# Gated cross-attention: the order of two splits of x at the end of the first group

## The edit

On VectorE, in `first_slots`, the split of x of batch 1 (of group 2) goes from behind `finish(0, 1)` to ahead of `add_pair(0, 2)`. On ScalarE, the cast of x of batch 2 goes from behind `tanh(0, 2)` to ahead of it. Nothing else changes.

```diff
@@ ScalarE, first group
             split_xt(2, 0, 1, 1)
             seed_delta(0, 1)
             square(0, 1)
+            split_xt(2, 0, 2, 1)
             tanh(0, 2)
-            split_xt(2, 0, 2, 1)
             square(0, 2)
             split_xt(2, 0, 3, 1)
             tanh(0, 3)
@@ VectorE, first_slots
                 fuse(0, 1, 0, 1)
                 finish(0, 0, stores=False)
                 split_xt(2, 0, 0)
+                split_xt(2, 0, 1)
                 add_pair(0, 2)
                 finish(0, 1, stores=False)
-                split_xt(2, 0, 1)
                 weigh(0, 2)
                 fuse(0, 2, 0, 1)
                 split_xt(2, 0, 2)
```

## The computation

```python
memory_proj = einsum('bme,de->bmd', memory, W_mem)
scores = einsum('bnd,bmd->bnm', x, memory_proj) / sqrt(512)
attn = softmax(scores, axis=-1)
memory_context = einsum('bnm,bmd->bnd', attn, memory_proj)
gate = sigmoid(einsum('bnf,df->bnd', concatenate([x, memory_context], -1), W_gate) + b_gate)
fused = x + gate * memory_context
out = fused * rsqrt(mean(square(fused)) + 1e-6) * norm_w
```

## Baseline

| | before |
|---|---|
| median of 3 runs | 257.59 us |
| profiled execution: time, span | 257.73 us, 255.9 us |
| TensorE matmul busy | 248.8 us (97%) |
| VectorE busy | 197.2 us (77%) |
| ScalarE busy | 119.0 us (46%) |
| mean granted TensorE clock | 0.992 |
| share of TensorE in the chain that ended last | 91% |

### Profiler output for the unedited kernel

The page is one execution under the profiler, slowest core; times in us unless marked ns, Lnnn a source line. Parts: engine busy times, 40 slices in busy tenths (PEclk is TensorE's granted clock), DMA queues, the critical chain, the costliest instruction groups (busy, mean ns, idle before and its releaser), DMA issues.

```text
span 255.9 us, 3908 instructions
## 1 busy us (share of the span) xinstructions
PE 248.8 (97%) x1234; PEld 208.1 (81%) x1234; DVE 197.2 (77%) x382; ACT 119.0 (46%) x295; POOL 25.2 (10%) x71
## 2 busy tenths in 40 slices
PE   8999999999999999999999999999999999999990
PEld 4788888878888888888888888888888888888890
DVE  3779988887689848897688857898488876587485
ACT  3677644542536335463455436353435524353332
POOL 1000001210111101111012101111012100111121
PEclk9999999999999999999999999999999999999996
DMA  6999912426544182522824273431424251311022
GB/s 189 405 415 399 419 61 80 170 82 213 216 130 139 77 330 100 189 90 83 330 82 164 82 291 160 161 126 68 178 76 170 86 182 64 123 44 53 28 82 82
DMA packets 15997, 41.07 MB, mean 160 GB/s; under 512 B 1776, under 2 KB 5616, under 8 KB 14064
## 3 DMA queue, kind: packets, MB, share of 16 engines
q1 hardware_dynamic: 15840, 40.77, 43.0%
q10 hardware_dynamic: 144, 0.13, 0.1%
HBM read 30.67 MB, written 10.22 MB: 160 GB/s over the span
## 4 chain that ended last, share of the span: by engine, by line
PE 91%; DVE 3%; issue 3%; DMA 1%; ACT 1%; POOL 0%; POOLq 0%; DVEq 0%
PE ps_gate L821 7%; PE ps_gate L819 7%; PE ps_gate L826 7%; PE ps_gate L827 7%; PE ps_gate L825 7%; PE ps_gate L820 7%; PE ps L819 7%; PE ps L821 7%; PE ps L820 7%; PE ps L885 6%; PE ps L907 5%; PE ps_ctx L827 2%; PE ps_ctx L825 2%; PE ps_ctx L826 2%; PE ps_ctx L819 2%
## 5 line engine op out<-in xcount | busy, mean ns | idle before, releaser
L353 ACT ACTIVATE row<-row 128x512 f32<-128x512 f32 x31 | 19.6, 633 | 25.1 <-DVE row L600 20.4
L346 ACT ACTIVATE squares<-row 128x512 bf16<-128x512 f32 x31 | 19.6, 633 | 18.4 <-DVE row L636 18.4
L274 POOL TENSOR_TENSOR safe_sq<-mean_sq,eps 128x1 f32<-128x1 f32 x31 | 5.9, 190 | 221.0 <-ACT squares L346 221.0
L600 DVE TENSOR_TENSOR row<-ps_gate,e_sum 128x512 f32<-128x512 f32 x14 | 9.7, 692 | 23.2 <-PE ps_gate L821 23.2
L819 PE MATMUL ps_gate<-wx_hi,xt_hi 128*128 128x512 f32 (+1 forms) x68 | 26.8, 394 | 0.0
L821 PE MATMUL ps_gate<-wx_hi,xt_lo 128*128 128x512 f32 (+1 forms) x68 | 26.2, 385 | 0.0
L820 PE MATMUL ps_gate<-wx_lo,xt_hi 128*128 128x512 f32 (+1 forms) x68 | 26.0, 383 | 0.0
L644 DVE SCALAR_TENSOR_TENSOR result<-row,inv_rms,gain 128x512 f32<-128x512 f32 x31 | 23.1, 744 | 0.6 <-POOL inv_rms L277 0.6
L340 ACT COPY ps_ctx<-ps_gate 128x512 f32<-128x512 f32 x14 | 8.0, 570 | 33.1 <-PE ps_gate L827 33.1
L819 PE MATMUL ps<-xt_hi,w_hi 128*128 128x512 f32 x56 | 22.1, 394 | 0.4 <-DVE a_lo L498 0.4
L636 DVE SCALAR_TENSOR_TENSOR row<-row,x_rows 128x512 f32<-128x512 f32 x31 | 21.4, 691 | 1.0
(11 more groups left out here) (158 smaller groups left out, 577.6 us busy)
## 6 DMA issues: line engine op xcount, KB each, us to landing
x_rows<-x_dram SPq DMA_DIRECT2D x8, 1024.0 KB, 5.1
out_dram<-result SPq DMA_DIRECT2D x31, 256.0 KB, 2.0
xt_raw<-x_t_dram SPq DMA_DIRECT2D x7, 1024.0 KB, 7.7
mt<-mem_t_dram SPq DMA_DIRECT2D x8, 512.0 KB, 3.5
m<-mem_dram SPq DMA_DIRECT2D x8, 512.0 KB, 3.3
blocks_dram<-spare SPq DMA_DIRECT2D x7, 256.0 KB, 2.0
spare<-blocks_dram SPq DMA_DIRECT2D x28, 64.0 KB, 2.0
x_rows<-head_dram SPq DMA_DIRECT2D x4, 384.0 KB, 5.8
```

The lines of the kernel that those rows point to most:

```text
L346: act.activation(squares[:, b % 2], row[:, at], ACT.Square, scale=SCALE, accum_out=mean_sq[:, b:b + 1]).then_inc(sq_done, 1)
L353: act.activation(row[:, at], row[:, at], ACT.Tanh, scale=0.5).then_inc(tanh_done, 1)
```

## Forecast, written ahead of the run

TensorE, busy 97% of the span, was taken to bound the kernel, with one wait of note at the head of group 1. VectorE's half 0.54 to 0.61 us, ScalarE's nothing: 257.59 - 0.56 = 257.03 us, range 256.75 to 257.40.

## Timing with the edit

The kernel needs nearly the same time, 0.24% less.

| | before | after |
|---|---|---|
| median, 15 runs each | 257.53 us | 256.97 us |
| ratio, 95% interval | | 0.9976 (0.9969 to 0.9983) |
| profiled execution: time, span | 257.73, 255.9 us | 256.74, 254.9 us |
| TensorE matmul busy | 248.8 us | 248.4 us |
| VectorE / ScalarE busy | 197.2 / 119.0 us | 197.4 / 119.1 us |

A forecast was written before the change was run, and what follows sets the result against it.

The forecast's parts named there:

- The wait at the head of group 1 is the one that matters, and nothing later waits: TensorE at the head of group 1: its wait for the first a_lo loses 0.54 us, restart about 0.07; no later wait.
- The group that already has the new order shows where a_lo will be (5.70 us behind the addition): End of group 1, already in the new order: 5.70 us instead of 6.24, so a_lo done at 52.03, 0.54 us earlier.
- TensorE starts 0.15 us behind the end of a_lo: Head of group 1: TensorE starts at 52.18, when its own pace brings it there, so the wait goes, wholly or nearly.
- 0.54 to 0.61 us come off the TensorE stream: Head of group 1, from VectorE's earlier split: 0.54 to 0.61 us saved, reaching the end since nothing later waits.
- the forecast 0.56: Whole kernel: the 0.56 us subtracted from 257.59 to give 257.03 us.
- the larger term: TensorE stream at the head of group 1: the 0.54 to 0.61 us expected to come off.
- ScalarE's cast is worth nothing and costs nothing: ScalarE ahead of the tanh: a 0.6 us cast fits into 1.66 us idle, over before the tanh can start; no effect.
- The feared case: ScalarE's late cast holds up tanh, weighting and a_lo, 0.6 us beyond the old time: 257.9 us; chance of slower 0.05.

## Looking back

### Why the prediction was right, and where its size was off

The main cause: the batches are worked in groups of four, and at the head of group 1 TensorE stood for the first low part of A = attn * memory (a_lo) of group 1, which VectorE wrote late because a split of x for batch 1 stood behind the addition for batch 2, while VectorE had idled 1.56 us ahead of that addition. Moving the split into the idle time brought a_lo 0.48 us nearer to the addition (6.24 to 5.76 us) and shortened TensorE's step at this place from 0.76 to 0.29 us. With this move alone the kernel took 256.99 us. The whole change took it from 257.53 to 256.97 us, ratio 0.9976 (0.9969 to 0.9983).

- *The wait at the head of group 1 is the one that matters, and nothing later waits.* Right. From the first matmul behind the wait to the last matmul of the kernel it takes 197.14 us before and 197.07 after; over the kernel before, the kernel after and four variants it lies between 197.07 and 197.21 us. With a second split moved behind the addition TensorE's step grew by 0.59 us and the median by 0.62 us. What the table of waits does not show is a shorter delay at the head of group 6, the same in all six kernels: a step of 0.28 or 0.29 us and one of 0.31, against a pace of 0.23. The Trainium skill, page "TensorE: Matmul & The Clock Gate", section "The mechanism", says that matmuls start and end strictly in program order; the traces agree, as the stall that grew from 0.36 to 0.96 us came out whole at the end and no later matmul filled it.
- *The group that already has the new order shows where a_lo will be (5.70 us behind the addition).* Nearly right: 5.76 us. The difference is in one gap between two small operations just ahead of a_lo, a reduction and a subtraction: from start to start it is 0.52 us in group 1 after the change and 0.45 in group 2 before it. Groups 2 to 5, which the kernel runs in a loop, all have 0.45 or 0.46 us there in the kernel before; groups 0, 1 and 6, written out outside the loop, have 0.52 or 0.53. Why they differ stays open, but group 6 was the better model. Its rows in the kernel before have the distance (194.03 to 199.79, 5.76 us) and the steps of TensorE (0.28 and 0.31 us) that group 1 got by the change:

```profile
194.03 0.69 DVE L600 TENSOR_TENSOR row<-ps_gate,e_sum 128x512 f32<-128x512 f32 x1 [0.83 <-PE ps_gate L821]
...
199.79 0.41 DVE L498 TENSOR_TENSOR a_lo<-ps,a_hi 128x256 fp32r<-128x256 f32 x1
```

```profile
200.07 0.40 PE L821 MATMUL ps_gate<-wx_hi,xt_lo 128*128 128x512 f32 x1
200.35 0.47 PE L819 MATMUL ps<-xt_hi,w_hi 128*128 128x512 f32 x1
200.66 0.39 PE L820 MATMUL ps<-xt_lo,w_hi 128*128 128x512 f32 x1
```

- *TensorE starts 0.15 us behind the end of a_lo.* Right: 0.15 us in the kernels before and after, with either half alone and with two late splits (there a_lo ends at 52.86, the matmul starts at 53.01). The Trainium skill, page "Perfetto Trace Analysis", section "Tensor Engine Instruction (MATMUL, LD_WEIGHTS)", has the start in the profile as that of the operand fetch, after the wait for the semaphore; the constant 0.15 us is compatible with a fixed cost of passing the release on, and no run takes it apart.
- *0.54 to 0.61 us come off the TensorE stream.* This is the step that missed, by size. At the changed place it was 0.47 us: 0.06 us of delay stayed, from the 0.06 us that a_lo came later than foreseen, and the slower restart (0.07 us in the next step) stayed too. It shrinks when a_lo comes earlier still: with a further operation of VectorE cut to 32 of its 512 columns the step was 0.23 us, the next one 0.26 instead of 0.30. Over the stream from 11 us to the last matmul 0.54 us came off, but 0.07 of them lie in the 197 us behind this place, where the six kernels scatter by 0.14. The interval of the timing (0.44 to 0.80 us) holds the 0.47 as well as the forecast 0.56, so that the medians differ by exactly the forecast 0.56 is partly luck and no proof of the larger term.
- *ScalarE's cast is worth nothing and costs nothing.* Right: alone it gave 257.60 us, ratio 1.0002 (0.9990 to 1.0014), with the wait unchanged. The feared case, that the cast holds the tanh up, did not come: the tanh started 0.72 us behind the addition's start with the change, 0.73 without. Its price of 257.9 us does not follow from its own terms: an a_lo 0.6 us beyond the old time makes 257.59 + 0.6 = 258.2 us, and with a_lo that much later, by a second split behind the addition, the kernel took 258.15 us. VectorE's half alone gave 256.99 us, ratio 0.9987 (0.9977 to 0.9996), with the same place of a_lo as the whole change. A small share of the cast, of the order of 0.1%, is not excluded by the timing. The traces show none beyond their scatter: from 11 us to the last matmul TensorE takes 238.69 us before, 238.66 with the cast alone moved, 238.20 with VectorE's half and 238.15 with both.

What could mislead: the spans of the two profiled executions differ by 1.0 us, nearly twice the gain. Of this 0.44 us were there within the first 12 us, long before anything changed, and come from the head of the run.

### What to carry to other kernels

Where the engine that bounds the kernel waits only once, follow the late releaser back to its last idle time: work that stands behind that idle time but whose inputs are ready before it can be moved in front, and the gain is at most the wait plus the restart. A later group that already has the wanted order gives the durations for it: one from inside the loop to 0.06 us here, one written out outside the loop, as the changed one is, to 0.01 us. A distance measured on one engine may hide work of another: here the chain to a_lo passed through a cast on ScalarE. Before trusting the difference of two profiled spans of a small gain, compare the start of the first instruction at the changed place in both.

### What the runs showed beyond what was expected

After a wait TensorE lost more than the wait: the step behind it was longer too. After waits of 0.36 and 0.96 us the next matmul started 0.31 us later instead of 0.23, and after a delay of only 0.06 us still 0.30 us later, so the added cost was about the same for a short delay as for a long one.

The rows of the weight loads show where it arises. The loads (PEld) for the matmuls at 51.96, 52.72 and 53.03, before the change:

```profile
51.74 0.19 PEld L821 LDWEIGHTS ps_gate<-wx_hi,xt_lo 128*128 128x128 f32 x1
52.69 0.19 PEld L819 LDWEIGHTS ps<-xt_hi,w_hi 128*128 128x128 f32 x1 [0.76 <-issue]
52.80 0.19 PEld L820 LDWEIGHTS ps<-xt_lo,w_hi 128*128 128x128 f32 x1
```

In the even stream the load for a matmul starts a whole step ahead of it, 0.22 us at 51.74. Behind the wait it starts at 52.69, only 0.03 us ahead of its matmul at 52.72; the next load follows 0.11 us later, at 52.80, and the matmul of that load 0.23 us behind it, at 53.03. With the operation of VectorE cut to 32 columns the load had 0.08 us of lead (51.57 to 51.65) and the step behind it was 0.26 us; in group 2 it had 0.11 us (82.17 to 82.28) and the step was 0.23, the plain pace. Nor does it take a wait: behind the sixteen 128x128 matmuls that end group 0 the load again leads by 0.03 us (50.70 to 50.73), and the next step is 0.31 us (to 51.04), though TensorE waits for nothing there that the profile shows. So the length of the step goes with the lead of the weight load. That the lead sets it is read from these rows; no run changed the lead alone.

The granted clock was 1.00, the 2.4 GHz level, in the stretch from 49 to 54 us before and after.
